# A twelve-stage decoder on one core: a new written-out order of its 2,337 steps, with fewer fillers of TensorE

### Which function is being tuned?

```python
x = ln(x + L0_attn(x))            # causal self attention, rotated q and k       "L0a"
x = ln(x + L0_xattn(x, ctx))      # cross attention                              "L0x"
x = ln(x + L0_ffn(x))             # quantised 128 -> 512, conv, silu, -> 128     "ffn0"
x = ln(x + L1_attn(x))            # attention across the 16 heads of one token   "heads1"
x = ln(x + L1_xattn(x, ctx))      # cross attention                              "L1x"
x = ln(x + L1_ffn(x))             # 16 experts, top 2, with capacity             "moe1"
x = ln(x + L2_attn(x))            # causal self attention, rotated               "L2a"
x = ln(x + L2_xattn(ctx, x))      # cross attention, full mask                   "L2x"
x = ln(x + L2_ffn(x))             # gated, 512 hidden, two gelu layers           "ffn2"
x = ln(x + L3_attn(x))            # scores f f^T + distance bias, softmax, f     "self3"
x = ln(x + L3_xattn(x, ctx))      # cross attention, causal mask                 "L3x"
x = ln(x + L3_ffn(x))             # 8 experts, weighted                          "moe3"
```

### What was edited?

Only the list STEPS changes. It holds the same items as before, except for the `warm` ones: 351 before, 213 after, so 2,337 steps become 2,199. The stages of the batch elements follow one another as before (FRONT_ORDER, SIDE_ORDER and TAIL_ORDER are kept); within that, items of different chains stand some places earlier or later. How many of `warm`, `max` and `pair` stand before the n-th of the 48 `x` items:

| n | 1 | 8 | 12 | 16 | 22 | 28 | 38 | 42 | 48 |
|---|---|---|---|---|---|---|---|---|---|
| warm before | 43 | 99 | 180 | 226 | 301 | 318 | 322 | 334 | 346 |
| warm after | 24 | 53 | 109 | 139 | 200 | 200 | 201 | 206 | 212 |
| max before | 70 | 132 | 143 | 154 | 211 | 286 | 330 | 342 | 352 |
| max after | 67 | 132 | 143 | 154 | 211 | 286 | 330 | 345 | 352 |
| pair before | 45 | 132 | 146 | 156 | 194 | 271 | 323 | 333 | 352 |
| pair after | 43 | 133 | 146 | 156 | 192 | 270 | 322 | 335 | 352 |

The diff, cut to the beginning, a stretch of the first half and the end:

```diff
@@ the list STEPS, 81 lines @@
-base project*6 pieces project*4 send pieces project send project*3 max*4 warm*2 max warm*2 max warm*2 max warm*2 max
-warm*2 max warm max warm max warm max warm max warm max warm max warm max warm max warm*2 max warm*2 max warm*2 max
-warm*2 max warm*2 max split project max turn warm*2 max warm*2 max pieces warm*2 max pair send pair max pair max
-pair*2 max value max pair value max pair*2 max value max pair*2 max value max pair*2 value max value pair max pair
-value max pair value max copy pair*2 max value max pair*2 warm max value max pair*2 max split pair value pair max
-value turn warm*2 out max pair value*2 max value*2 copy pair max pair warm max project*2 max warm*2 max warm*2 max
...
-value*2 hv mean hm h0*2 hv silu0 copy silu0*2 warm*6 out silu0 warm*4 mix hm h0t wo ht warm*2 h0t x square warm h0b
-wo warm mean h0t x h0b qkv square warm h0t mean x h0b warm*4 h0b project*2 qkv project hs wo project q0x pieces
-warm*6 q0t hs hv hm send warm h0 warm*6 max h0 hv silu0 warm*4 max silu0 warm*6 max warm*2 max warm*2 max warm*2 max
-silu0 warm*2 max warm*2 max warm*2 max silu0 square warm*2 max warm*2 max split h0t warm*2 turn qkv hm h0t warm*3
-pair h0b pair h0t qkv pair*2 warm*2 pair value h0b pair value pair hs value h0t pair mean copy pair warm*6 value*2
-h0b*2 pair hs warm*3 value hv copy hm out*2 hv wo x warm*5 mix square warm wo square mean*2 hm warm*2 ht x qkv x log
-wo ew top gu square warm*3 mean x rank ew*2 gu project dn ew project gu project hs dn*2 project ew gu*2 warm*4 qkv ew
-pieces hs warm dn send dn gu ew warm*6 gu max hv ew dn ew max warm*5 max warm*2 max warm*2 max hm dn max gu*2 ew qkv
...
-gu wo dn turn square gu dn mean dn max pair acc x max pair wo log max pair*2 ew*2 top ew value square pair value pair
-mean gu max gu value pair max dn copy pair*2 max value max value ew max pair dn max gu max ew gu max split value dn
-out copy ew gu out turn dn gu mix dn pair x pair dn ew wo ew gu square gu dn mean dn pair*2 x value pair acc log ew
-pair ew pair value pair top value pair*2 copy wo gu square out gu value*3 ew dn copy ew gu mean dn gu out dn ew gu dn
-ew mix gu dn ew*2 gu wo dn x square gu dn mean dn x fin warm acc log top ew warm*5 gu ew gu wo warm dn ew*2 dn gu*2
-square dn ew gu ew dn gu ew dn gu dn ew gu dn mean dn warm*3 acc x fin wo square fin warm*2 mean x warm*5 fin
+base project*8 pieces warm project*2 send pieces project max project max warm send max warm max*2 warm max warm*2 max
+warm max warm*2 max*2 warm max*2 warm max*2 project max*2 project max warm max warm*2 max*3 warm*2 max split warm
+project max turn max warm pieces max warm max pair*2 max pair max pair value pair max pair max pair value pair max
+pair*2 max value max value pair max pair*2 max pair max value max value pair*2 max project warm max value*2 copy pair
+max value max pair*2 warm max send value max pair value max pair project pair*2 warm split max pair turn max
+project*2 max*2 value max out max value*2 max*2 warm*2 max value*2 max rest project pieces copy max pair*2 max*2
...
+mean hm h0t wo ht warm h0t square warm h0b warm x wo square h0b h0t mean warm h0t qkv mean warm*2 x h0b x warm*3
+project warm h0b project*2 warm qkv hs warm wo warm q0x warm*2 q0t hs project warm pieces hv h0 warm send warm max h0
+warm*5 max*2 warm max warm max warm max warm*2 max*2 warm*5 silu0 hm qkv warm max silu0 warm*2 square max silu0 max
+split silu0 warm h0t warm turn h0t warm h0b warm h0t pair warm hv pair warm*3 pair h0b pair warm pair*2 warm hs value
+warm h0t qkv h0b value warm pair warm pair*2 mean warm*2 value hm pair copy hv warm h0b hs hm value*2 warm hv out
+value copy out wo x mix wo square*2 warm mean hm mean warm x*2 warm ht warm log wo warm ew warm square warm*2 ew top
+mean warm x gu rank gu ew project dn*2 ew project gu*2 warm qkv project hs warm ew warm project warm dn*2 warm gu qkv
+hs pieces send warm ew*2 dn warm*3 max hv gu*2 qkv max dn max warm ew warm max warm max*2 hm gu max tables2 warm hv
...
+copy out ew gu max mix gu turn max wo square dn max gu dn mean dn pair max pair*2 x acc max pair log ew pair max
+value top value pair*2 value copy pair wo gu max ew gu value*2 max square pair dn ew*2 pair max gu max dn gu value ew
+max split dn ew gu turn dn out copy ew gu dn mean out pair dn ew mix gu x gu wo pair dn*2 square pair*2 mean acc pair
+x pair value*2 pair log value ew copy pair ew top pair value pair value gu wo ew value gu out square copy dn ew gu
+out mean dn gu ew mix dn gu ew dn gu wo x ew dn*2 ew gu square gu dn mean dn x fin acc log ew*2 warm*5 top gu ew wo
+gu dn gu dn ew*2 gu square dn gu ew dn gu dn ew*2 gu dn gu dn mean dn x acc fin wo square fin mean warm x warm fin
```

More of the change, by code:

```diff
@@ L293 @@
[L293 to L312, removed]
@@ L313 @@
-square dn max gu dn mean dn pair max value acc max x pair wide pair max wo value max square pair mean max value w3 x
-project*4 g2 max g2 max g2 max g2 project max pair*2 pieces max hid2 max copy pair*2 max send split hid2 turn pair
-warm*5 max hid2 max value max pair value max pair value copy max pair*2 out pair max value pair max value pair max
-pair value max pair out pair max pair value pair wide max value pair max pair value mix max pair*2 value*2 max wo
-copy pair*2 max value pair max square hid2 pair max value max pair value max pair value out pair max value*2 pair max
@@ L318 @@
-hid2 value*2 copy max split hid2 turn hid2 out mean pair mix hid2 wo pair*2 x wo square pair mean x pair value*2
-pair*2 wide project pair project*2 square pair project value g2*2 pieces g2*2 mean value pair hid2*2 send hid2 max
-value wide pair*2 max value pair max pair value*2 pair max pair copy hid2 max pair*2 value max value pair*2 max value
-pair max pair out value max pair*2 value max value*3 copy max split hid2 x out hid2 mix hid2 wo square hid2 mean x
-turn wo project*2 square f3 project*2 pair s3*2 value pieces fk3 pair pt3 pair pt3*3 pair mean wo x send pair max
@@ L323 @@
-square value max pair max mean f3 max value max pair x max pair copy project max pair*2 max value max s3 project max
-s3 max value fk3 split project*2 value pieces send copy turn pt3*4 out*2 wo square mix warm*2 pair max pair mean wo
-pair square max x pair*2 max mean x wide pair max value project*2 g2 project max g2*2 max g2 max value project value
-hid2*2 max pair*2 max hid2 max pair*2 max split pieces copy hid2 wide out turn send value*3 copy hid2 out hid2 mix
-hid2 wo hid2 pair square pair max wo pair max mean pair x pair max value*2 square pair max wide value max pair g2
@@ L328 @@
-copy g2 max g2*2 mean max pair value x pair max hid2*3 max value max pair hid2 wide value max hid2 copy split out
-hid2 out hid2 mix hid2 wo turn wo square f3 mean pair square x s3*2 fk3 warm*2 pt3*4 mean x wo f3 square pair*2 mean
-x s3*2 fk3 value pt3*4 project*2 wo square log pair value ew project top pair*2 mean ew value x copy project pieces
-pair gu out gu project dn send project ew*2 warm*6 gu project pair project max dn pair max value max warm*2 max dn
-pair max value ew max value ew copy max warm*2 max gu out pieces max gu dn max send gu mix dn ew max ew split warm*2
@@ new lines @@
+max value max pair*2 warm max send value max pair value max pair project pair*2 warm split max pair turn max
+project*2 max*2 value max out max value*2 max*2 warm*2 max value*2 max rest project pieces copy max pair*2 max*2
+pair*2 max out pair max value pair max mix value pair max pair wo max pair value max square pair*2 value max pair*2
+value pair max pair value pair max send value*2 copy pair mean split max pair value turn pair x max pair value max
+pair value max pair value max pair project value max pair*2 value max value*2 pair max pair max project pair max
@@ new lines @@
+project*2 max out pieces copy pair value max pair*2 out pair max value max pair*2 send max value pair max masks
+value*2 mix pair max value pair wo pair max value pair max square pair value pair max copy pair mean max value pair*2
+x max out split value pair*2 max value project turn value pair max pair project value*2 max value*2 project*2 pieces
+pair*2 max*2 send pair*2 max pair max*2 copy value max pair*2 value max pair value max pair out pair value pair value
+pair*2 split mix value pair value*2 turn w0 pair*2 copy wo max pair*2 value*2 pair*2 value pair square pair max value
@@ new lines @@
+mean max x pair value max pair warm project pair value max warm pair*2 project value*2 out project copy pair project
+max pair value max pieces pair out max value pair mix max value pair*2 copy max wo send square pair max warm split
+out warm mean x turn value*2 max value max copy out project max mix pair max wo warm square max warm*2 project pair*2
+max value max mean max pair project x max pair q0x max warm value pair value q0t max copy split h0 turn h0 warm*3
+silu0 out silu0 warm value silu0*2 pair h0t project pair h0t pair warm h0b pair h0t value pieces h0b send pair h0t
@@ new lines @@
```

(55 more changed lines are left out.)

3 lines of the change are left out of this document (removed).

### What did one profiled run look like?

The page is one execution under the profiler, slowest core; times in us unless marked ns, Lnnn a source line. Parts: engine busy times, 40 slices in busy tenths (PEclk is TensorE's granted clock), DMA queues, the critical chain, the costliest instruction groups (busy, mean ns, idle before and its releaser), DMA issues.

```text
span 1536.9 us, 25690 instructions
## 1 busy us (share of the span) xinstructions
PE 1397.3 (91%) x9405; PEld 651.1 (42%) x9464; DVE 1092.8 (71%) x2373; ACT 762.0 (50%) x1055; POOL 354.6 (23%) x470
## 2 busy tenths in 40 slices
PE   4689999887788898898899999999999999999998
PEld 2234443432333444444235545444344443445554
DVE  5688888898898898698878676764345524367776
ACT  1056876554234433213558552476755556454652
POOL 2224451015313434304532120122312100020000
PEclk8799999998899999899999999999999999999999
DMA  6622324000100310430232223230402321033111
GB/s 158 164 65 64 71 44 87 7 2 1 30 14 16 72 33 21 93 78 12 55 84 45 67 61 83 70 91 3 110 2 52 90 53 69 2 67 74 30 59 50
DMA packets 50361, 86.36 MB, mean 56 GB/s; under 512 B 13750, under 2 KB 42230, under 8 KB 45942
## 3 DMA queue, kind: packets, MB, share of 16 engines
q1 hardware_dynamic: 50238, 84.71, 23.6%
HBM read 66.95 MB, written 15.60 MB: 54 GB/s over the span
## 4 chain that ended last, share of the span: by engine, by line
PE 66%; DVE 18%; DMA 5%; issue 4%; SPq 3%; ACT 2%; POOL 1%; ACTq 0%; POOLq 0%; DVEq 0%
PE ps L942 8%; PE ps L1096 7%; PE ps L868 6%; PE ps L1149 5%; PE ps L1069 5%; PE ps L1062 4%; PE ps L1063 4%; DVE MX L1323 4%; PE ps L903 4%; PE ps L875 3%; PE ps L777 3%; PE ps L824 2%; PE ps L991 2%; DMA SIDE<-in_experts 2%; DMA KH<-scratch 2%
## 5 line engine op out<-in xcount | busy, mean ns | idle before, releaser
L1323 DVE TENSOR_REDUCE MX<-ps 128x3 f32<-128x462 f32 (+5 forms) x704 | 412.1, 627 | 144.6 <-PE ps L875 103.6
L1754 ACT ACTIVATE WORK<-ps 128x1024 f32<-128x1024 f32 (+1 forms) x352 | 318.6, 945 | 102.9 <-PE ps L903 65.6
L1149 PE MATMUL ps<-pack,const 128*128 128x512 bf16 x643 | 169.9, 392 | 20.4 <-ACT WORK L1762 14.6
L868 PE MATMUL ps<-KH,QH 48*128 48x154 bf16 (+5 forms) x1536 | 131.7, 255 | 37.1 <-DVE MX L1323 22.0
L2009 POOL TENSOR_TENSOR HEADS<-HEADS 128x512 f32<-128x512 f32 x64 | 100.5, 1602 | 256.0 <-ACT HEADS L1823 190.1
L942 PE MATMUL ps<-WORK,VA 128*18 128x512 f32 (+3 forms) x1536 | 156.5, 495 | 1.2 <-POOL WORK L1995 1.2
L1848 ACT ACTIVATE SIDE<-ps 128x512 f32<-128x512 f32 x96 | 57.0, 597 | 191.9 <-PE ps L1063 191.7
L1995 POOL TENSOR_SCALAR_AFFINE_SELECT WORK<-WORK 128x256 f32<-128x256 f32 (+1 forms) x192 | 93.8, 497 | 230.3 <-ACT WORK L1754 229.6
L868 PEld LDWEIGHTS ps<-KH,QH 48*128 48x128 bf16 (+1 forms) x1536 | 58.6, 94 | 170.3 <-DVE MX L1323 108.0
L1697 ACT ACT_TABLE_LOAD x96 | 123.2, 1283 | 2.5 <-PEq L2291 0.8
L1069 PEld LDWEIGHTS ps<-SIDE 128*128 128x128 f32 x768 | 98.8, 196 | 42.2 <-issue 28.9
(11 more groups left out here) (283 smaller groups left out, 2102.6 us busy)
## 6 DMA issues: line engine op xcount, KB each, us to landing
SIDE<-in_experts SPq DMA_DIRECT2D x96, 192.0 KB, 2.4
scratch<-HQ SPq DMA_DIRECT2D x48, 192.0 KB, 3.0
QH<-scratch SPq DMA_DIRECT2D x48, 192.0 KB
SIDE<-in_wide SPq DMA_DIRECT2D x8, 1024.0 KB, 5.9
QH<-scratch SPq DMA_DIRECT2D x48, 128.0 KB
scratch<-HK SPq DMA_DIRECT2D x16, 192.0 KB, 3.2
QH<-scratch SPq DMA_DIRECT2D x48, 64.0 KB
KH<-scratch SPq DMA_DIRECT2D x16, 192.0 KB
```

The source lines that it names most:

```text
L868: mms[b] = pe.matmul(banks[b][:, c * pitch:c * pitch + width], qr[b][:, h, t * 128:t * 128 + 128], kr[b][:, h, 0:width], start=(c == 0), s ...
L1149: pe.matmul(ps[:, UB, :], C("ident"), zeros, start=(n == 0), stop=False, skip_group_check=True)
L1323: dve.tensor_reduce(MX[:, 32 * b + i0:32 * b + i0 + cnt], src, AX.X, ALU.max, negate=True).then_inc(freed, 1)
L1754: act.activation(PB[:, N % NSLOT, :, lo:hi], wide_banks("pair", F, n)[:, :, lo:hi], ACT.Exp).then_inc(sem("exp_done"), 1)
```

### How long did it take before?

| | |
|---|---|
| median of 3 runs | 1542.01 us |
| profiled execution, its time / its span | 1538.65 us / 1536.9 us |
| TensorE busy | 1397.3 us (91%), 9405 matmuls |
| of it fillers, L1149 | 169.9 us, 643 recorded matmuls |
| VectorE busy | 1092.8 us (71%) |
| ScalarE busy | 762.0 us (50%) |
| GpSimd busy | 354.6 us (23%) |
| mean granted clock of TensorE | 0.972 |

### What was expected?

The prediction took the second half as bound by TensorE alone and the first as without a single owner. Removed fillers (-33 us), a lower clock (+11) and reordering (-3) took 1542 to 1517 us, range 1490 to 1550.

### Faster or slower?

Faster: a run takes 0.78% less time than it did.

The changed kernel takes 1528.96 us (median of 7 runs, 1525.9 to 1534.37) against 1542.01 us before (7 runs, 1532.45 to 1547.06). The ratio is 0.9922 with a 95% interval of 0.9896 to 0.9948: faster by 0.8%, about 12 us. The direction was forecast and the time lies in the stated range, but the gain is half of the forecast 25 us.

The account below looks back on a forecast made before the run.

Parts of the forecast that it names:

- The first half has no single owner, the second is bound by TensorE alone.: Up to 800 us the chain alternates between score products and VectorE's maxima; after it TensorE is busy 721.89 of 737 us.
- 37 removed filler items of the second half free 16 us, as TensorE has hardly any gap there.: After 800 us: 74 filler matmuls of 0.264 us make 20 us, of which 16 us counted as time the path loses.
- the forecast's own sum: Whole kernel: 1542 - 33 + 11 - 3 = 1517 us, for removed fillers, lower clock and local reordering.
- Of the removed fillers of the first half, a third is on the path, 17 us.: Up to 800 us: 202 filler matmuls make 53 us, most only turning into idle time behind VectorE; a third, 17 us, gained.
- the forecast's terms for fillers and clock: Whole kernel: 33 us gained by removed fillers, against 11 us lost by the first half's lower clock.
- The clock of the first half falls from 0.95 to 0.93 and costs 11 us.: Up to 800 us: with fewer fillers the granted clock falls, stretching 528 us of real products by 11 us.
- The local reordering is worth 3 us.: Moving maxima, values and side items by a few places was put at 3 us gained.
- The path to the other side: Only 8 us of fillers leave the path, first-half clock 0.90 costs 29 us: about 1563 us; slower by over 0.3%: 0.16.

### Why was the prediction right on the direction and wrong on the size?

The main cause of the measured 0.8%: the new fillers fit the new order, and of the two halves of the change only both together gain. The new fillers in the old order took 1557.91 us (ratio 1.0135), and the new order without any filler 1555.25 us (1.0097), the same as the old order without any (1.0104); with both, the ratio is 0.9922. By the norms, the 48 instructions of VectorE that each finish a stage, the gain is made between the 8th and the 22nd, about 22 us, and 14 us are given back between the first and the 8th.

What the traces add on the parts: 7.7 us of the gain lie between the 8th and the 9th norm, where fewer fillers alone, in the old order, saved 6.1 us. Another 12.5 us lie between the 18th and the 19th, where the new order alone, without fillers in either kernel, saved 6.8 us. The 14 us of loss come with the new order too (14.6 us without fillers in either). What makes order and fillers fit is only read from the waits, not tested by itself: with fewer fillers in the old order TensorE waits longer for experts' weights (10.1 us before, 17.1 with the new fillers, 21.3 with none), in the new order hardly at all (2.0 us with the new fillers, 4.8 with none).

- **"The first half has no single owner, the second is bound by TensorE alone."** The part on the second half was wrong: some 20 us of TensorE's work left it, and from the 22nd norm to the last it took 729.6 us before and 729.1 after. The busy share of 98% was right, the conclusion from it was not.
- **"37 removed filler items of the second half free 16 us, as TensorE has hardly any gap there."** This step failed; it was the forecast's gain on which the reading above rested. In the traces the changed kernel gained 0.5 us from the 22nd norm to the last (729.6 to 729.1), not 16; without this term the forecast's own sum would have been 1533 us. A busy TensorE was taken for proof that its fillers delay something. With those items alone removed from the kernel before, the time rose to 1547.12 us (1.0061): the waits for expert weights behind the 22nd norm grew from 2.8 to 12.1 us, one of them to 7.9 us, in which the granted clock fell to 0.50 for 10.2 us. An engine that is busy with work nobody waits for is not bound by it. The changed kernel loses nothing there; its order waits for expert weights for 2.0 us in all, against 10.1 before.
- **"Of the removed fillers of the first half, a third is on the path, 17 us."** One share for all 101 items does not hold, and the chain does not say what a filler costs. Thinning 19 filler items to 5 between the 8th and the 9th norm alone gave 1536.87 us (0.9965), about 5 us, for 28 matmuls that are worth 7.4 us at 0.264 us each: some 70% there, not a third. In the stretch itself 6.1 us were gained, by the fillers' own time and not by their waits: fillers there had waited 5.6 us until ScalarE had copied the bank that they write, and with 5 of them left, fillers and real products waited 6.9 us for the same copy. But the whole new set of fillers in the old order lost 1.35%, clock included, where the forecast's terms for fillers and clock come to a gain of 22 us. Its waits for VectorE's maxima rose from 22.0 to 50.0 us.
- **"The clock of the first half falls from 0.95 to 0.93 and costs 11 us."** The clock did so exactly. Its price alone was not measured, since no run changed the clock without the fillers. One run speaks for a smaller price than that of stretching all real products: with no filler at all in the old order the clock up to 800 us was 0.84 and the kernel lost only 1.04%, 16 us. Ahead of the first norm the clock was 0.75 instead of 0.89 and the time 10 us longer; behind it, at 0.86 instead of 0.96 up to 800 us, the time saved on fillers made up for it (1368.8 against 1369.6 us from the first norm to the last).
- **"The local reordering is worth 3 us."** This step failed too, in the other direction. With the new fillers in both, the new order is 1.0135 - 0.9922 = 2.1%, some 33 us, faster than the old; with no fillers in either it gains nothing. It is made of opposite parts: undoing the change up to the 8th norm alone gave 1518.45 us (0.9836), 13 us better than the change, so that the new list behind the 8th norm is worth about 25 us. The table of how many items stand before each norm hid this, since it says nothing of what an item passes when it moves by a few places.
- The range of 1490 to 1550 us held the time, but by luck as much as by the sum: the gain put on the late fillers was not there, and the gain of the order was several times the 3 us. The path to the other side (the removed fillers stood in waits for VectorE, 8 us off the path, clock at 0.90) did not come for the change. The kernel with the new fillers in the old order comes near it: it was slower by 19 us, with the waits for maxima more than doubled, but at a clock of 0.93 up to 800 us.

What stays open: which items between the first and the 8th norm cost the 14 us. TensorE idles there for 25.7 us instead of 13.6, at a clock of 0.96 instead of 0.99, and score products wait for the maxima's banks for 8.1 us instead of 3.9; no run moved single items there. Open is also the difference between the changed kernel and the one that has the new list up to the 22nd norm and the old one behind it (1528.96 and 1534.78 us; 0.9922 and 0.996, whose intervals just overlap). In the traces it lies ahead of the first norm, with equal lists, and may be the start's own scatter; that the new second half adds a little is not ruled out by the times.

### What carries over to other kernels?

A filler costs its own time where the engine would have gone on to work that is waited for, and at times more (8 us more in one stretch here), and it earns by the clock that it keeps up. Both are set by its place, so test it in the order in which it will run; neither a count of fillers nor the busy share of the engine nor a share of the chain tells its worth. A wait that ends just before a filler is not thereby its price: look whether the next product takes it over when the filler is gone. When a written-out order changes, lay the two traces side by side by a milestone that both pass in the same sequence, and try the list in parts: here a change of 0.8% was a gain of 22 us and a loss of 14, and the part without the loss gave 1.6%. Time saved ahead of a transfer can come back as a wait for it: before removing fillers from a stretch where TensorE looks full, look for the DMA wait that they cover.

### What was not expected of the hardware?

- A granted clock of 0.909 over the whole kernel, against 0.972, cost only 1.04% (1553.18 us), with 351 filler items gone. VectorE's busy time was 1091.8 us against 1092.8.
- The start can scatter with an equal list: up to the first norm, one kernel took 160.4 us at a clock of 0.89 and another with the same items 167.2 us at 0.85. With no fillers it was 172.7 us at 0.75. Five kernels with the old list up to there took 161.1 to 163.0 us. Single traces that differ by less than 7 us can therefore differ by nothing but their start.
- Behind that start, equal lists repeat closely in some stretches and not in others. The changed kernel and the one with only its first half new agree within 0.2 us in each stretch from the 12th norm to the 19th. But from the 22nd norm to the last, three kernels with equal lists there took 729.6, 733.3 and 734.1 us. A difference of some 4 us in a long stretch of a single trace is thus no finding.
- 59 of the 702 filler products are missing in the trace of before (643 recorded), and none of the 426 after, so the fall of TensorE's busy time from 1397.3 to 1358.2 us understates what was removed.
